# DLRM tower: the second half of the layer-2 weights loaded from ScalarE's queue in two transfers, and one more tile with GpSimd additions

### Which function is being tuned?

```python
e = stack([tbl_f[ids[:, f]] for f in range(39)], axis=1)   # 512 samples x 39 fields x 16
x0 = xk = e
for W in (f0, f1, f2):                                     # compressed interaction network
    z = einsum('bfd,bgd->bfgd', x0, xk).reshape(b, f * g, d)
    xk = einsum('bpd,pm->bmd', z, W)                       # 128 maps each
    outs.append(xk)
z = sum(concatenate(outs, axis=1), axis=-1)                # 512 x 384
h = relu(concatenate([z, dense_ctx], axis=1) @ W_top1 + b_top1)
h = relu(h @ W_top2 + b_top2)
y = h @ W_top3
```

### What was edited?

`f1` is loaded in three transfers: fields 0 to 20 as before from SyncE's queue, fields 21 to 32 and fields 33 to 38 from ScalarE's queue, behind its first copy of turned embeddings (`copy_first_e(0)`). The third part that is cast and split has 12 fields and not 11, the fourth 6 and not 7. GpSimd's additions of product banks begin with tile 59 and not with tile 60.

```diff
-MERGED_FROM = NT - GT
+MERGED_FROM = NT - GT - 1
...
-W1_HALVES = [slice(0, 7), slice(7, F // W1_FIELDS)]
-W1_PARTS = [slice(0, 12 * M), slice(12 * M, 21 * M), slice(21 * M, 32 * M), slice(32 * M, F * M)]
+W1_LOADS = [slice(0, 7), slice(7, 11), slice(11, F // W1_FIELDS)]
+W1_PARTS = [slice(0, 12 * M), slice(12 * M, 21 * M), slice(21 * M, 33 * M), slice(33 * M, F * M)]
+W1_LOAD_OF = (0, 0, 1, 2)
 W1_PART_AT = {0: 0, 3: 1, 5: 2, 8: 3}
...
-        w1_in = [sem(f"w1_in_{h}") for h in range(2)]
+        w1_in = [sem(f"w1_in_{h}") for h in range(len(W1_LOADS))]
...
         def load_w1(eng, h):
-            eng.dma_start(w1_raw.rearrange("p (c n) -> p c n", n=W1_FIELDS * M)[:, W1_HALVES[h], :],
-                          f1.rearrange("c p n -> p c n")[:, W1_HALVES[h], :]).then_inc(w1_in[h], 16)
+            eng.dma_start(w1_raw.rearrange("p (c n) -> p c n", n=W1_FIELDS * M)[:, W1_LOADS[h], :],
+                          f1.rearrange("c p n -> p c n")[:, W1_LOADS[h], :]).then_inc(w1_in[h], 16)
...
             write_first(1)
-            load_w1(sp, 1)
             load_first_fields(1)
...
             def cast_w1(h):
-                act.wait_ge(w1_in[h // 2], 16)
+                act.wait_ge(w1_in[W1_LOAD_OF[h]], 16)
...
             copy_first_e(0)
+            for h in range(1, len(W1_LOADS)):
+                load_w1(act, h)
             copy_first_hi(0)
```

### What did one profiled run look like?

The page is one execution under the profiler, slowest core; times in us unless marked ns, Lnnn a source line. Parts: engine busy times, 40 slices in busy tenths (PEclk is TensorE's granted clock), DMA queues, the critical chain, the costliest instruction groups (busy, mean ns, idle before and its releaser), DMA issues.

```text
span 632.2 us, 10222 instructions
## 1 busy us (share of the span) xinstructions
PE 609.3 (96%) x2953; PEld 465.4 (74%) x2953; DVE 553.0 (87%) x1186; ACT 522.4 (83%) x1708; POOL 347.2 (55%) x307
## 2 busy tenths in 40 slices
PE   1799999999999999999999999999999999989998
PEld 1587777777777777777777777777777777776673
DVE  3498889999999999998999999999999899988880
ACT  2287788888888888889988888988888998989572
POOL 6785858586658474656576574847474330025300
PEclk9999999999999999999999999999999999989999
DMA  5755322322322222222222232222322110401000
GB/s 158 206 130 119 84 63 80 92 58 69 73 68 67 59 72 67 65 73 52 74 56 65 60 73 69 66 60 68 71 60 78 42 43 5 167 2 33 2 0 0
DMA packets 69982, 43.46 MB, mean 69 GB/s; under 512 B 48515, under 2 KB 55107, under 8 KB 69798
## 3 DMA queue, kind: packets, MB, share of 16 engines
q1 hardware_dynamic: 63882, 40.14, 23.4%
q0 software_dynamic: 5120, 1.29, 2.3%
q10 hardware_dynamic: 924, 1.38, 0.7%
HBM read 39.44 MB, written 2.07 MB: 66 GB/s over the span
## 4 chain that ended last, share of the span: by engine, by line
PE 90%; DVE 3%; POOL 2%; DMA 2%; ACT 1%; issue 1%; SPq 0%; DVEq 0%; ACTq 0%
PE l L865 22%; PE l L866 22%; PE l L867 22%; PE l L795 11%; PE l L821 3%; POOL looked L448 2%; PE l L885 2%; DVE cur L704 1%; PE l L909 1%; PE l L906 1%; PE l L907 1%; DMA gram<-f 1%; PE et L768 1%; PE l L804 1%; PE l L803 1%
## 5 line engine op out<-in xcount | busy, mean ns | idle before, releaser
L603 ACT ACTIVATE prod<-l,e_tile 128x128 f32<-128x128 f32 x1536 | 450.7, 514 | 38.4 <-PE l L867 30.4
L865 PE MATMUL l<-w_lo,cur_hi 128*128 128x512 f32 (+1 forms) x640 | 285.2, 446 | 4.6 <-DVE w_lo L657 3.7
L866 PE MATMUL l<-w_hi,cur_lo 128*128 128x512 f32 (+1 forms) x640 | 248.3, 388 | 0.0
L867 PE MATMUL l<-w_hi,cur_hi 128*128 128x512 f32 (+1 forms) x640 | 248.2, 388 | 0.0
L704 DVE TENSOR_REDUCE cur<-prod 128x64 f32<-128x1664 f32 (+1 forms) x128 | 236.0, 1844 | 0.8 <-POOL prod L515 0.8
L734 DVE SCALAR_TENSOR_TENSOR acc<-l,e_tile,acc 128x128 f32<-128x128 f32 x704 | 201.5, 344 | 28.1 <-PE l L867 28.0
L470 POOL TENSOR_TENSOR rows<-rows 117x512 f32<-117x512 f32 x105 | 135.7, 1297 | 102.5 <-DMA rows<-scratch 101.4
L461 POOL DMA_INDIRECT looked<-table,idx x150 | 146.4, 976 | 36.0 <-issue 31.4
L865 PEld LDWEIGHTS l<-w_lo,cur_hi 128*128 128x128 f32 x640 | 120.9, 189 | 46.6 <-ACT prod L603 10.6
L866 PEld LDWEIGHTS l<-w_hi,cur_lo 128*128 128x128 f32 x640 | 121.2, 189 | 39.3 <-issue 19.5
L867 PEld LDWEIGHTS l<-w_hi,cur_hi 128*128 128x128 f32 x640 | 121.0, 189 | 24.9
(11 more groups left out here) (73 smaller groups left out, 293.3 us busy)
## 6 DMA issues: line engine op xcount, KB each, us to landing
rows<-scratch SPq DMA_DIRECT2D x120, 234.0 KB
looked<-table,idx POOLq DMA_INDIRECT x160, 4.6
rows<-f SPq DMA_DIRECT2D x1, 2496.0 KB, 9.4
e_block<-e_tile SPq DMA_DIRECT2D x128, 9.8 KB
rows<-scratch_first SPq DMA_DIRECT2D x12, 117.0 KB
gram<-f SPq DMA_DIRECT2D x1, 1344.0 KB, 9.6
gram<-f SPq DMA_DIRECT2D x1, 1152.0 KB, 6.2
scratch<-looked SPq DMA_DIRECT2D x15, 72.0 KB, 2.3
```

What stands on the lines that cost most here:

```text
L603: last = nc.scalar.activation(prod[:, par, :, r * FB + j], bank[:, j * M:(j + 1) * M], ACT.Copy, scale=e_tile[:, i % 2, q, f:f + 1])
L865: nc.tensor.matmul(out, hi, w1_lo[:, cols], start=True, stop=False)
L866: nc.tensor.matmul(out, lo, w1_hi[:, cols], start=False, stop=False)
L867: nc.tensor.matmul(out, hi, w1_hi[:, cols], start=False, stop=True).then_inc(layer2_bank, 1)
```

### What were the times without the change?

| | us |
|---|---|
| median of 3 runs (lowest to highest) | 633.35 (633.34 to 635.67) |
| profiled execution, time | 634.25 |
| profiled execution, span | 632.2 |
| TensorE busy | 609.3 (96%) |
| VectorE busy | 553.0 (87%) |
| ScalarE busy | 522.4 (83%) |
| GpSimd busy | 347.2 (55%) |
| mean granted TensorE clock | 0.995 |

### What did the forecast say?

The prediction took TensorE to set the end, being busy without a gap between 40 and 100 us. Its terms, 2.5 + 1.0 + 1.1 = 4.6 us saved, gave 628.8 us, range 626.6 to 631.2.

### What happened to the run time?

Faster: a run takes 0.85% less time than it did.

With the change the kernel takes 628.78 us (median of 6 executions, 628.42 to 629.24), beside 634.15 us before (6 executions, 633.34 to 635.67): ratio 0.9915, 95% interval 0.9899 to 0.9931. The profiled execution took 628.96 us, its span is 627.1 us (632.2 before), and its mean granted clock is 1.00.

What follows compares the result with a forecast made beforehand.

Steps and rivals of the forecast that it cites:

- earlier weights: Start, first tile: split weights land near 25.1 us against 27.94, so TensorE resumes about 2.5 us earlier, near 28.5.
- TensorE's clock at the start: Behind the start's idle stretch: a shorter gap keeps the granted clock up, saving 1.5 us, judged likelier than not, weighted 1.0.
- shorter reductions: Tail: VectorE's two reductions of tile 59 shrink from 1.88 to about 1.34 us each, taking 1.1 us off TensorE's wait.
- all of the lead was to be carried to the end: From 40 to 100 us TensorE has no gap, so idle time removed ahead of it should reach the end.
- The way to the other side: Second half of embeddings lands late, VectorE's pairs and tile 2 stall: about 637 us; chance of slower 0.04.

### Why was the prediction right in its sum, and where its terms missed?

The forecast was 628.8 us, from 2.5 us for earlier weights, 1.0 for TensorE's clock at the start (1.5, weighted) and 1.1 for shorter reductions. Measured were 628.78 us. That the two agree to the tenth is luck: the forecast took 4.6 us off a median of 633.35 us, and the measured gain is 5.4 us off 634.15, the median of all six executions of the kernel before. Its sum lacked the clock at the tail and a wait on the way there, and put the earlier weights too high. The main cause is that TensorE waits less at two places, and keeps its full clock behind both: 3.2 us came at the start and 2.5 at the tail, with 0.65 given back between them, in the two profiles.

**Earlier weights, forecast 2.5 us.** The direction and the mechanism hold; the size was too large. In the profile after, TensorE resumed 1.7 us earlier, at 29.32 and not at 31.02. The forecast had the transfer issued 1.7 us earlier and about 1.2 us shorter; it was issued 0.6 us earlier (21.06 for 21.66) and was 1.35 us shorter (4.93 us from issue to cast for 6.28). Over more profiles, TensorE resumed at 31.02, 31.17 and 32.49 us in the profiles of three kernels that load the weights as before (31.6 on average), and at 29.32, 28.78 and 29.95 in those of three with the change's loads (29.35): 2.2 us. In a fourth with the old loads, whose gap was filled with extra matmuls, the split weights were ready at 29.4 us, so the average difference is rather 1.7 us with it, and the old loads vary by 3 us. The split into two transfers did more of it than the queue. The part that tile 0 waits for took 4.7 to 4.9 us from issue to cast where the transfer of 1,152 KB took 5.8 to 7.3. The issue came less early than forecast because the copy that it stands behind came between 19.75 and 21.74 us from one profile to the next. With both transfers on SyncE's queue TensorE resumed at 29.24 us all the same.

**The clock at the start, forecast 1.5 us at better than even odds.** It came: the granted clock between 31 and 40 us rose from 0.81 to 1.00, and TensorE's lead grew from 1.7 us at its resumption to 3.2 by tile 1. So the two terms of the start, forecast at 3.5 us together, gave 3.2, the first 0.8 short and the second 0.5 over its weighted value. The half clock is no fixed cost of the kernel before, though. With GpSimd's additions alone and the old loads, the gap happened to be 2.10 us and the clock stayed up.

**Shorter reductions, forecast 1.1 us.** They measured 1.0: the tail gained 2.5 us in the profiles, of which 1.5 is the clock's. The reductions shrank as forecast, from 1.88 to 1.34 us each; the Gram products that wait for them came 0.9 us sooner, and what they waited for last was then ScalarE's `prod`.

**A term left out: the clock at the tail.** The sum had none, although the same kind of gap stood there, 1.68 us of waiting ahead of the Gram products, with matmuls 0.43 us apart behind it. With TensorE kept busy in that gap and the reductions as before, the tail fell from 36.44 to 34.92 us: 1.5 us that the forecast did not have. This too is no fixed cost. In five of the 12 executions in which the gap at the start was filled and the tail left as it was, the mean granted clock is 1.000, the value of the profiles without any half clock (one such stretch gives 0.997), so the tail's half clock did not come.

**A wrong step: all of the lead was to be carried to the end.** TensorE was busy without a gap from 40 to 100 us, and from that it was argued that nothing else bound the kernel. But a busy engine does not show how far behind it the next producer is. GpSimd's low parts for group 4 were ready 2.9 us ahead of their use, and the lead of 3.2 us ran into them: 0.65 us lost in the profile after. With both new transfers on SyncE's queue the lead was 3.35 us and nothing was lost, since the low part happened to be ready 0.8 us sooner: the slack moves from one execution to the next. With the weights' change alone, an execution in which GpSimd was 1.8 us later than in the profile after lost 4.6 us there: a wait of 2.8 us, and the clock that fell behind it. That kernel's executions scatter from 629.2 to 636.7 us; how much of that is this wait is not shown. With the split pairs begun one group later the wait was gone (479.78 us from the cast of group 1 to that of group 15, beside 480.09 and 483.99 in those two profiles).

**The way to the other side** was that the large transfer would make the stores and loads of the second half of embeddings late, for about 637 us. In the profile after, SyncE's loads did begin at 26.10 and not at 23.03 us, but that need not come from the change: with the same weights' transfers and the additions left out they began at 22.48, and with the old transfers and the additions alone at 24.44. TensorE had no wait between its resumption and the one near 160 us.

In the two profiles the start is thus 0.3 us short of the forecast and the tail 1.4 over it (1.5 for the clock, 0.1 less for the reductions), and 0.65 was lost between: 5.1 us for 4.6. The errors pull against each other, and the sum came out close.

### What carries over to other kernels?

When a stall ahead of TensorE is priced, price the stretch behind it too: the same matmuls at half clock cost 1.5 to 1.8 us here at each of three places, in those executions in which the clock fell. Ahead of carrying a lead to the end, look at the engines that feed the bound one by their own schedule, and read the slack between "ready" and "used" at each of their inputs; a lead beyond the smallest slack can be lost there, and the slack itself differs between executions (none to 2.8 us of waiting at one input here). Where only the first part of a load is waited for, a separate transfer for that part can be worth more than an earlier place in a queue. When a forecast takes an event's time from one profile, look at other executions: the copy that the new issue stands behind moved by 2 us.

### What did the runs show of the hardware?

The half clock was granted from 31.2 to 34.7 and from 556.9 to 560.3 us in the kernel before, and from 162.3 to 165.7 with the weights alone, and matmuls of 512 columns then started 0.43 us apart and not 0.23. The idle time ahead of it was 3.65, 1.68 and 2.77 us, and TensorE had been back at work for 0.2, 1.1 and 0.6 us when the clock fell. With the tail's gap filled, and the start as in the kernel before, it fell at 31.9 us, within an idle stretch of 4.52 us. But after 2.10 us of idling, at the start with the additions alone, and after 1.55 us with both transfers on SyncE's queue, the clock stayed at full. The length of the gap alone thus does not decide. The work around it differed too: the gap of 1.68 us is followed by the 32 small Gram matmuls, and those of 2.10 and 1.55 us by matmuls of 512 columns. No run separates this from chance. The Trainium skill, TensorE: Matmul & The Clock Gate, "What's actually happening", has two levels, 1.2 and 2.4 GHz, and a monitor that is free-running and is not reset when a kernel starts, so that the transition falls differently from run to run; 0.43 against 0.23 us agrees with two levels, and the gaps of 1.68 and 2.10 us with opposite outcomes and the falls within a gap or 0.2 to 1.1 us behind it are in keeping with the second point, while no run here shows the monitor itself.

The mean granted clock sorts the executions of the kernel before. A profile with two half-clock stretches has a mean of 0.995, with one 0.997 and with none 1.000. Of the 48 that stood beside the experiments, the 26 at 0.995 have a median of 635.16 us, the 15 at 0.997 one of 632.94, and the 4 at 1.000 one of 630.17; the other three are below 0.995, at 635.3 to 636.7. All six of the kernel after are at 1.000, with a median of 628.78, 1.4 us under those 4. They were not run side by side with them, but much of what the change brings seems to be that it makes the rare good case the usual one. What the waits and the clock are each worth in the medians, these runs do not separate.
